# Gated attention and quantised FFN on one core: tiles of two heads by eight batches, weights rounded once and taken by Sign, written-out first and last stages

## The chip, the cores and the metric

One NeuronCore of a Trainium2 chip runs the whole program. The time is device microseconds of one execution, as the median of three; lower is better.

## What is computed

The reference, cut to what matters (16 batches, 256 rows of 512; L = 512, heads of 8 rows, so 32 heads):

```python
k_ = v_ = ctx;  q_ = layernorm(x)                       # (B, H, 8, L)
kv = einsum('bhil,bhjl->bijhl', k_, v_)
out = irfft(rfft(kv, 2L) * rfft(ssm_kernel, 2L))[..., :L] + kv * D   # a causal convolution along L
x = x + tanh(g_xattn) * einsum('bijhl,bhil->bjhl', out, q_)
h = silu(bit_linear(layernorm(x), w_gate)) * bit_linear(layernorm(x), w_up)     # (.., 2048)
x = x + tanh(g_ffn) * bit_linear(rms_norm(h, ln_weight), w_down)
# bit_linear: rows quantised to 8 bits, weights to -1, 0, 1: clip(round(w / mean|w|), -1, 1)
```

## The kernel before, in words

The work is cut into 16 groups of 4 heads and 8 batches. A group has two tiles of 128 rows (before: 4 batches by all 4 heads each). For each of its four heads u, GpSimd forms the 36 pair products (`products`), ScalarE and GpSimd split them into a high and a low part (`split_hi`, `split_lo`), TensorE convolves them with Toeplitz blocks of the head's kernel in 30 matmuls of 288 columns, in two halves of 15 (`conv`, L469), all into the one PSUM tile `y_ps`; VectorE multiplies `y_ps` by q (`multiply`, L782 to L805) and adds up over i (`add_up`, L816). `conv` of the next head waits for that multiplication. Then the tile is turned back (`turn_back`), the residual added, the row normalised and rounded (`residual`, `centre`, `round_x`), turned (`turn_x`), and multiplied by the gate and up weights in 8 chunks of a group (`gate`, `up`, L445; `silu`, `gated`, `square`, `weigh`, `maximum`), and last by the down weights (`round_h`, `turn_h`, `take_h`, `down` L430, `finish` L942). All turns of rows share one PSUM bank, `t_ps`, whose order of use is the table `BANK_USES`.

Below, "a half" is one call of `conv`; a group has eight of them.

Each engine runs its own fixed list: a software pipeline of stages (`run_stages`), in which stage n works on groups n to n-5; stages -2 to 6 are unrolled, then a loop of two stages a turn, then unrolled stages again. The weights are prepared inside the first stages (`if s.num == ...`): 12 chunks of 1 MB are loaded into memory that is still free, ScalarE sums |w| (`sum_weight` L534), TensorE totals (`total` L353), VectorE makes the scale (`scale_weight`), GpSimd rounds by adding a large constant (`round_weight` L1031), VectorE narrows to bf16 and clips above (`narrow_weight` L732), TensorE turns 16 blocks a chunk in bf16 (`turn_weight` L369), VectorE clips below and writes float16 (`take_weight` L746). SyncE issues all DMAs in one fixed order, and waits there for buffers to come free. The convolution's kernel rows are split on VectorE (`split_kernel`), stored to DRAM (`store_kernel`), and read back as Toeplitz rows (`load_toep` L278).

## Time and profile before

| | |
|---|---|
| median of 3 | 784.38 us (783.3 to 785.27) |
| the profiled execution's own time | 784.63 us |
| its span, first to last instruction | 782.8 us |
| busy: PE / DVE / ACT / POOL | 703.8 / 660.1 / 535.1 / 581.0 us |
| mean granted TensorE clock | 0.97 |
| first convolution matmul | 54.5 us |

In the profile PE is TensorE's matmuls and PEld its weight loads, DVE is VectorE, ACT ScalarE, POOL GpSimd, SPq SyncE's DMA queue. Matmuls overlap in the records, so a group's busy time is more than its share of the path; starts of neighbouring groups give the cadence.

### The profile page before, as it was taken

How to read it: one execution, taken by the hardware profiler on the slowest of the kernel's cores; microseconds unless marked ns; L12 is line 12 of the kernel's file. 1: busy time of each engine (PE TensorE's matmuls, PEld its weight loads, DVE VectorE, ACT ScalarE, POOL GpSimd, SP SyncE). 2: the span in 40 equal slices, each digit the busy share in tenths (PEclk: the TensorE clock that was granted, in tenths of full speed). 3: DMA queues.
4: the chain of work that ended last, by engine and by line, in shares of the span. 5: the costliest groups of instructions: out<-in, count | busy, mean ns of one | idle time of the engine just before them, and what ended most of it. 6: DMA issues, size and time to landing. Idle time of an engine off the chain costs nothing.

```text
span 782.8 us, 15173 instructions
## 1 busy us (share of the span) xinstructions
PE 703.8 (90%) x4678; PEld 510.4 (65%) x4678; DVE 660.1 (84%) x1556; ACT 535.1 (68%) x916; POOL 581.0 (74%) x537
## 2 busy tenths in 40 slices
PE   0257568999999999999999999999999999999985
PEld 0247566677777777777777767777777677775442
DVE  0469879999998989898999999998989898999761
ACT  5445416586777786868787776777777868766882
POOL 0697576898879788878787878888787878773550
PEclk9958879999999999999999999999999999999998
DMA  7736614352534434253534342423344243331101
GB/s 283 206 113 207 220 45 117 75 141 53 126 85 117 100 96 121 71 130 70 131 71 129 73 128 68 128 77 119 95 105 110 74 130 74 75 80 43 28 16 39
DMA packets 39774, 81.55 MB, mean 104 GB/s; under 512 B 2128, under 2 KB 2128, under 8 KB 39088
## 3 DMA queue, kind: packets, MB, share of 16 engines
q1 hardware_dynamic: 39728, 80.98, 39.1%
q8 instruction: 24, 0.39, 0.2%
q14 instruction: 22, 0.18, 0.1%
HBM read 72.42 MB, written 8.55 MB: 103 GB/s over the span
## 4 chain that ended last, share of the span: by engine, by line
PE 79%; DVE 8%; DMA 8%; SPq 2%; issue 2%; ACT 1%; DVEq 0%; ACTq 0%
PE y_ps L469 30%; PE d_ps L430 14%; PE u_ps L445 13%; PE g_ps L445 13%; DMA toep<-kernel_rows 5%; PE t_ps L420 4%; PE t_ps L378 3%; DMA ctx_rows<-in_ctx_dram 2%; DVE oT L816 2%; PE t_ps L401 2%; DVE prod L782 1%; PE t_ps L410 1%; DVE h L732 1%; ACT hT L574 1%; DVE prod L797 1%
## 5 line engine op out<-in xcount | busy, mean ns | idle before, releaser
L469 PE MATMUL y_ps<-kv_hi,toep 128*128 128x288 f32 x1280 | 295.4, 311 | 17.0 <-DVE prod L805 9.3
L469 PEld LDWEIGHTS y_ps<-kv_hi,toep 128*128 128x128 f32 x1280 | 218.0, 193 | 24.8 <-issue 19.6
L1068 POOL TENSOR_TENSOR h<-h,wln 128x512 f32<-128x512 f32 x128 | 164.4, 1287 | 87.0 <-ACT sq_junk L627 87.0
L469 PE MATMUL y_ps<-kv_lo,toep 128*128 128x288 f32 x640 | 192.2, 300 | 0.0
L1092 POOL TENSOR_TENSOR kv_lo<-kv,kv_hi 128x1152 fp32r<-128x1152 f32 x64 | 170.9, 2670 | 3.8 <-ACT kv_hi L645 3.8
L816 DVE TENSOR_REDUCE oT<-prod 128x256 f32<-128x2048 f32 x64 | 146.0, 2282 | 0.1
L445 PE MATMUL g_ps<-wg,xT 128*128 128x512 f16 x512 | 131.8, 380 | 1.3 <-ACT h L637 1.3
L445 PE MATMUL u_ps<-wu,xT 128*128 128x512 f16 x512 | 131.9, 380 | 0.3
L469 PEld LDWEIGHTS y_ps<-kv_lo,toep 128*128 128x128 f32 x640 | 123.7, 193 | 1.1
L430 PE MATMUL d_ps<-wd,hT 128*128 128x512 f16 x512 | 122.4, 383 | 2.2 <-ACT hT L574 2.2
L637 ACT ACTIVATE h<-g_ps,g_scale 128x512 f32<-128x512 f32 x128 | 88.0, 687 | 53.1 <-PE g_ps L445 53.0
L1080 POOL TENSOR_TENSOR kv<-kT 128x1024 f32<-128x1024 f32 x64 | 122.5, 1915 | 1.2
L878 DVE TENSOR_TENSOR h<-u_ps,h 128x512 f32<-128x512 f32 x128 | 88.0, 687 | 30.2 <-PE u_ps L445 27.5
L782 DVE TENSOR_TENSOR prod<-y_ps,qT 128x512 f32<-128x512 f32 x128 | 81.9, 682 | 24.4 <-PE y_ps L469 24.4
L645 ACT ACTIVATE kv_hi<-kv 128x1152 fp32r<-128x1152 f32 x64 | 74.5, 1164 | 19.5 <-PE y_ps L469 15.4
L884 DVE TENSOR_REDUCE h_mx<-h 128x1 f32<-128x512 f32 x128 | 82.8, 676 | 3.4 <-POOL h L1068 3.4
L430 PEld LDWEIGHTS d_ps<-wd,hT 128*128 128x128 f16 x512 | 49.1, 99 | 55.6 <-ACT hT L574 2.8
L627 ACT ACTIVATE sq_junk<-h 128x512 f16<-128x512 f32 x128 | 80.6, 629 | 0.1
L445 PEld LDWEIGHTS g_ps<-wg,xT 128*128 128x128 f16 x512 | 47.3, 98 | 50.9 <-ACT h L637 2.8
L445 PEld LDWEIGHTS u_ps<-wu,xT 128*128 128x128 f16 x512 | 44.4, 98 | 43.8 <-DVE h L878 1.8
L574 ACT ACTIVATE hT<-t_ps 128x1024 f16<-128x1024 f16 x64 | 64.9, 1014 | 4.0 <-PE t_ps L420 3.9
L616 ACT ACTIVATE h<-h,h_qs 128x2048 f32<-128x2048 f32 x32 | 63.9, 1997 | 1.9 <-DVE h_qs L933 1.9
(120 smaller groups left out, 988.7 us busy)
## 6 DMA issues: line engine op xcount, KB each, us to landing
toep<-kernel_rows SPq DMA_DIRECT2D x64, 512.0 KB, 5.7
q_rows<-in_x_dram SPq DMA_DIRECT2D x32, 256.0 KB
ctx_rows<-in_ctx_dram SPq DMA_DIRECT2D x32, 256.0 KB
res_rows<-in_x_dram SPq DMA_DIRECT2D x32, 256.0 KB
out_dram<-out_rows SPq DMA_DIRECT2D x32, 256.0 KB
h<-in_L_ffn_w_up_dram SPq DMA_DIRECT2D x3, 1024.0 KB, 18.0
h<-in_L_ffn_w_down_dram SPq DMA_DIRECT2D x3, 1024.0 KB, 8.6
wu<-in_L_ffn_w_gate_dram SPq DMA_DIRECT2D x2, 1024.0 KB, 6.6
```

The costliest lines, as they stand in the source:

```text
L430: last = nc.tensor.matmul(d_ps[:], hT[:, n, :], wd[:, n, :], start=(n == 0), stop=(n == IB - 1))
L445: last = nc.tensor.matmul(ps[:], xT[t][:, n, :], w[:, n, c * L:(c + 1) * L], start=(n == 0), stop=(n == KB - 1))
L469: last = nc.tensor.matmul(dst, r[:, part, (NB - 1 - d) * P:(NB - d) * P], data[:, c:c + w], start=(d == 0 and m == 0), stop=(d == k and m ...
L627: nc.scalar.activation(junk[:], h_tile(s, lag, t)[:, c * L:(c + 1) * L], ACT.Square, accum_out=h_ss[:, t, c:c + 1]).then_inc(sq_done, 1)
L637: nc.scalar.activation(h_tile(s, lag, t)[:, c * L:(c + 1) * L], g_ps[:], ACT.Silu, scale=g_scale[:, s.par(lag), t, :]).then_inc(silu_done, 1)
L782: nc.vector.tensor_tensor(win(prod, pair * half, [o, LB], [1, 2], [2, HD]), win(y_ps, 2 * HD * half, [YB, LB], [HD, 2], [1, HD]), win(q, a ...
L816: nc.vector.tensor_reduce(out=dst, in_=win(prod, 0, [2, LB * HD], [LB * 2 * HD, HD // 2], [1, 2]), axis=AX.XY, op=ALU.add).then_inc(red_do ...
L878: nc.vector.tensor_tensor(part, u_ps[:], part, ALU.mult).then_inc(a_done, 1)
L884: nc.vector.tensor_reduce(out=h_mx[:, t, c:c + 1], in_=h_tile(s, lag, t)[:, c * L:(c + 1) * L], axis=AX.X, op=ALU.max, apply_absolute_valu ...
L1068: nc.gpsimd.tensor_tensor(part, part, wln[:, c * L:(c + 1) * L], ALU.mult).then_inc(b_done, 1)
L1080: nc.gpsimd.tensor_tensor(win(dst, 0, [PAIRS, LB], [HD, 4], [1, HD]), win(k, u * EXT, [w, LB], [0, 4], [1, HD]), win(k, u * EXT, [w, LB], ...
L1092: nc.gpsimd.tensor_tensor(kv_lo[u % 2][:], kv[u % 2][:], kv_hi[u % 2][:].bitcast(F32), ALU.subtract).then_inc(lo_done, 1)
```

## The change

- A tile is now 2 heads by all 8 batches, so it can be turned back after two heads instead of four; `kT`, `qT` and `oT` are split by tile, and k and q are copied as one run of elements.
- Weights: VectorE (gate, up) or GpSimd (down) rounds a chunk once; TensorE turns the float32 chunk, four blocks into one bank, 48 batches in all; ScalarE writes the float16 weight by Sign of (value minus the constant). `narrow_weight` and the VectorE `take_weight` are gone. The down weights go through one bank, `d_ps`; two of their chunks are loaded twice (2 MB more).
- The first stages (before stage 5) and what follows stage 16 are written out on every engine (`fill`, `drain`), and the order within a stage is another one. The stages between keep a stage's form, the loop is stages 6 to 13.

```diff
--- before.py
+++ after.py
-GH, GB, TB = 4, 8, 4
+GH, GB, TH = 4, 8, 2
 GROUPS = (H // GH) * (B // GB)
-TILES = GB // TB
-GROWS = GH * HD
+TILES = GH // TH
...
-FIRST, FIRST_FULL, LAST_FULL, LAST = -2, 7, GROUPS - 1 - 1, GROUPS - 1 + 5
+FIRST, FIRST_FULL, LAST_FULL, LAST = 5, 6, 13, 16
...
+        early = [w[:].rearrange("p a b -> p (a b)").bitcast(F32)[:, i * I:(i + 1) * I] for w in (wu, wd) for i in range(2)]
+        late = [rows[:] for rows in h]
+        w_buf = [early, late, late[2:] + early[2:]]
+        again = late[2:]
...
+        def rounded_rows(w, c):
+            return again[c - 2] if w == 2 and c >= 2 else w_buf[w][c]
+
+        def weight_bank(w, part):
+            return (g_ps, u_ps)[part % 2] if w < 2 else d_ps
+
+        def weight_home(w, c, part):
+            if w < 2:
+                return (wg, wu)[w][:, part:part + 1, c * L:(c + 1) * L]
+            return wd[:, 4 * part:4 * part + 4, c * P:(c + 1) * P]
+
         def dram_rows(d, s, lag, t):
...
 
-                    sp.wait_ge(w_turned, 2 * (4 * (w - 1) + c) + 2)
+                    sp.wait_ge(w_turned, (12, 16, 28, 32)[k])
...
+            def reload_weight(w, c):
+
+
+                sp.wait_ge(w_turned, 36 + 4 * (c - 2))
+                sp.dma_start(again[c - 2], A["w_down"].rearrange("(c p) n -> c p n", p=P)[c]).then_inc(w_in[w][c], 16)
...
+            def fill():
+
+                load_kernel(); load_ctx(G[0], 0, 0); load_ctx(G[0], 0, 1); load_q(G[0], 0, 0); load_q(G[0], 0, 1)
+                store_kernel(); load_weight(0, 0); load_toep(G[0], 0, 0); load_toep(G[0], 0, 1); load_weight(0, 1)
+                load_weight(0, 2); load_weight(0, 3); load_ctx(G[1], 0, 0); load_toep(G[0], 0, 2); load_gates()
+                load_toep(G[0], 0, 3); load_residual(G[0], 0, 0); load_q(G[1], 0, 0); load_weight(1, 0)
+                load_ctx(G[1], 0, 1); load_q(G[1], 0, 1); load_toep(G[1], 0, 0); load_weight(1, 1); load_weight(1, 2)
+                load_toep(G[1], 0, 1); load_residual(G[0], 0, 1); load_weight(1, 3); load_ctx(G[2], 0, 0)
...
-            def turn_weight(w, c):
-
-
-                pe.wait_ge(w_narrowed, 4 * w + c + 1)
-                narrow = w_buf[w][c].bitcast(BF16)
-                for half in range(2):
-
-                    wait(pe, w_taken, 2 * (4 * w + c) + half - 1)
-                    bank_w = (g_ps, u_ps)[half][:].bitcast(BF16)
-                    for q in range(8):
-
-                        at = (q % 4) * L + (2 * half + q // 4) * P if w < 2 else (8 * half + q) * P
-                        at += at // (I // 2) * (I // 2)
-                        last = nc.tensor.transpose(bank_w[:, q * P:(q + 1) * P], narrow[:, at:at + P], ident_bf)
-                    last.then_inc(w_turned, 1)
+            def turn_weight(w, c, part):
+
+
+                pe.wait_ge(w_rounded[w], c + 1)
+
+                wait(pe, w_taken, order(w, c, part) - (1 if w < 2 else 0))
+                rows = rounded_rows(w, c)
+                for q in range(4):
+                    at = q * L + part * P if w < 2 else (4 * part + q) * P
+                    last = nc.tensor.transpose(weight_bank(w, part)[:, q * P:(q + 1) * P], rows[:, at:at + P], ident[:])
+                last.then_inc(w_turned, 1)
...
-                    wait(pe, red_done, s.count(GH, lag, GH))
+                    pe.wait_ge(red_done, s.count(GH, lag, TH * (t + 1)))
                     for n in range(NB):
-                        src = oT[s.par(lag)][:, n, TB * t:TB * (t + 1), :].rearrange("p b r -> p (b r)")
+                        src = of_tile(oT, s, lag, t)[:, n].rearrange("p b r -> p (b r)")
...
+                        if s.turn is None and s.num - lag == 0 and t == 0:
+
+                            pe.wait_ge(w_taken, 48)
...
-                        pe.wait_ge(w_taken, 24)
+                        pe.wait_ge(w_taken, 32)
...
+            def fill():
+
+                turn_k(G[0], 0, 0); turn_k(G[0], 0, 1); turn_q(G[0], 0, 0); turn_q(G[0], 0, 1); conv(G[0], 0, 0)
+                conv(G[0], 0, 1); conv(G[0], 0, 2); conv(G[0], 0, 3); turn_k(G[1], 0, 0); total(0); conv(G[0], 0, 4)
+                turn_weight(0, 0, 0); turn_weight(0, 0, 1); conv(G[0], 0, 5); turn_weight(0, 0, 2)
+                turn_weight(0, 0, 3); turn_weight(0, 1, 0); turn_back(G[0], 0, 0); turn_weight(0, 1, 1)
+                turn_weight(0, 1, 2); conv(G[0], 0, 6); turn_k(G[1], 0, 1); conv(G[0], 0, 7); turn_weight(0, 1, 3)
...
+                conv(G[1], 0, 7); turn_weight(1, 2, 2); turn_weight(1, 2, 3); turn_x(G[0], 0, 0); turn_weight(1, 3, 0)
+                turn_weight(1, 3, 1); turn_weight(1, 3, 2); turn_weight(1, 3, 3); conv(G[2], 0, 0); gate(G[0], 0, 0)
+                turn_q(G[2], 0, 0); conv(G[2], 0, 1); up(G[0], 0, 0); gate(G[0], 0, 1); up(G[0], 0, 1); total(2)
+                gate(G[0], 0, 2); up(G[0], 0, 2); turn_x(G[0], 0, 1); gate(G[0], 0, 3); up(G[0], 0, 3)
+                turn_weight(2, 0, 0); turn_k(G[3], 0, 0); gate(G[0], 0, 4); turn_weight(2, 0, 1); up(G[0], 0, 4)
...
+                turn_k(s, 1, 1); gate(s, 4, 4); down(s, 5, 0, 1); up(s, 4, 4); gate(s, 4, 5); turn_back(s, 3, 0)
+                conv(s, 2, 2); turn_h(s, 5, 1, 0); up(s, 4, 5); conv(s, 2, 3); turn_h(s, 5, 1, 1); down(s, 5, 1, 0)
+                gate(s, 4, 6); turn_q(s, 1, 0); down(s, 5, 1, 1); turn_back(s, 3, 1); conv(s, 2, 4); up(s, 4, 6)
+                conv(s, 2, 5); turn_x(s, 3, 0); gate(s, 4, 7); up(s, 4, 7); turn_q(s, 1, 1); gate(s, 3, 0)
+                conv(s, 2, 6); up(s, 3, 0); conv(s, 2, 7); turn_h(s, 4, 0, 0); gate(s, 3, 1); up(s, 3, 1)
+                turn_h(s, 4, 0, 1); gate(s, 3, 2); down(s, 4, 0, 0); turn_k(s, 0, 0); conv(s, 1, 0); up(s, 3, 2)
+                turn_x(s, 3, 1); gate(s, 3, 3); up(s, 3, 3); conv(s, 1, 1)
...
-            def take_in(dst, ext, t):
-
-                n = TB * GH
-                src = t_ps[:].rearrange("p (l a i) -> p l a i", l=NB, i=HD)
-                base = t * n * ext
-                nc.scalar.activation(win(dst, base, [GB * GH * ext, NB], [ext, n], [1, HD]), src, ACT.Copy)
-                nc.scalar.activation(win(dst, base + HD, [GB * GH * ext, NB], [ext, n], [1, ext - HD]),
-                                     src[:, :, :, 0:ext - HD], ACT.Copy).then_inc(bank_taken, 1)
+                                         accum_out=sums[:, 8 * w + 2 * k + half:8 * w + 2 * k + half + 1]).then_inc(w_summed, 1)
+
+            def take_weight(w, c, part):
+
+                act.wait_ge(w_turned, order(w, c, part) + 1)
+                home = weight_home(w, c, part)
+                nc.scalar.activation(home, weight_bank(w, part)[:].rearrange("p (a b) -> p a b", b=home.shape[-1]), ACT.Sign,
+                                     bias=neg_magic[:]).then_inc(w_taken, 1)
+
+            def take_in(dst):
+
+                src = t_ps[:].rearrange("p (n i) -> p n i", i=HD)
+                nc.scalar.activation(win(dst, 0, [EXT, LB * TH], [1, HD]), src, ACT.Copy)
+                nc.scalar.activation(win(dst, HD, [EXT, LB * TH], [1, EXT - HD]), src[:, :, 0:EXT - HD],
+                                     ACT.Copy).then_inc(bank_taken, 1)
 
...
+            def fill():
+
+                take_k(G[0], 0, 0); take_k(G[0], 0, 1); split_hi(G[0], 0, 0); normalise(G[0], 0, 0)
+                normalise(G[0], 0, 1); take_q(G[0], 0, 0); take_q(G[0], 0, 1); sum_weight(0, 0); split_hi(G[0], 0, 1)
+                split_hi(G[0], 0, 2); sum_weight(0, 1); sum_weight(0, 2); sum_weight(0, 3); split_hi(G[0], 0, 3)
+                take_k(G[1], 0, 0); take_weight(0, 0, 0); take_weight(0, 0, 1); gate_tanh(); take_weight(0, 0, 2)
+                take_weight(0, 0, 3); take_weight(0, 1, 0); split_hi(G[1], 0, 0); take_weight(0, 1, 1)
...
-            def narrow_weight(w, c):
-
-
-                dve.wait_ge(w_rounded, 4 * w + c + 1)
-                halves = lambda a: a.rearrange("p (h x) -> p h x", h=2)
-                nc.vector.tensor_scalar(halves(w_buf[w][c].bitcast(BF16))[:, :, 0:I // 2], halves(w_buf[w][c]),
-                                        MAGIC, 1.0, ALU.subtract, ALU.min).then_inc(w_narrowed, 1)
-
-            def take_weight(w, c):
-
-                for half in range(2):
-                    dve.wait_ge(w_turned, 2 * (4 * w + c) + half + 1)
-                    bank_w = (g_ps, u_ps)[half][:].bitcast(BF16)
-                    if w < 2:
-                        dst = (wg, wu)[w][:, 2 * half:2 * half + 2, c * L:(c + 1) * L]
-                        src = bank_w.rearrange("p (a b) -> p a b", b=L)
-                    else:
-                        dst = wd[:, 8 * half:8 * half + 8, c * P:(c + 1) * P]
-                        src = bank_w.rearrange("p (a b) -> p a b", b=P)
-                    nc.vector.tensor_scalar(dst, src, -1.0, None, ALU.max).then_inc(w_taken, 1)
+            def round_weight(w, c):
+
+
+                dve.wait_ge(w_scale, w + 1)
+                dve.wait_ge(w_summed, 8 * (w + 1))
+                nc.vector.tensor_scalar(w_buf[w][c], w_buf[w][c], w_inv[:, w:w + 1], MAGIC, ALU.mult,
+                                        ALU.add).then_inc(w_rounded[w], 1)
...
+            def fill():
+
+                split_kernel(); front_stats(G[0], 0, 0); front_mean(G[0], 0, 0); front_stats(G[0], 0, 1)
+                front_mean(G[0], 0, 1); front_bias(G[0], 0, 0); front_bias(G[0], 0, 1); multiply(G[0], 0, 0)
+                add_up(G[0], 0, 0); multiply(G[0], 0, 1); scale_weight(0); round_weight(0, 0); add_up(G[0], 0, 1)
+                round_weight(0, 1); multiply(G[0], 0, 2); front_stats(G[1], 0, 0); residual(G[0], 0, 0)
+                front_mean(G[1], 0, 0); add_up(G[0], 0, 2); front_bias(G[1], 0, 0); row_mean(G[0], 0, 0)
+                round_weight(0, 2); multiply(G[0], 0, 3); add_up(G[0], 0, 3); front_stats(G[1], 0, 1)
+                round_weight(0, 3); multiply(G[1], 0, 0); residual(G[0], 0, 1); front_mean(G[1], 0, 1)
+                row_mean(G[0], 0, 1); row_maximum(G[0], 0, 0); add_up(G[1], 0, 0); row_maximum(G[0], 0, 1)
+                multiply(G[1], 0, 1); front_bias(G[1], 0, 1); scale_weight(1); round_weight(1, 0); add_up(G[1], 0, 1)
+                round_weight(1, 1); row_clip(G[0], 0, 0); row_invert(G[0], 0, 0); multiply(G[1], 0, 2)
+                row_scale(G[0], 0, 0); round_weight(1, 2); residual(G[1], 0, 0); front_stats(G[2], 0, 0)
+                round_weight(1, 3); row_mean(G[1], 0, 0); front_mean(G[2], 0, 0); add_up(G[1], 0, 2)
...
-                nc.gpsimd.tensor_scalar(w_buf[w][c], w_buf[w][c], w_inv[:, w:w + 1], MAGIC, ALU.mult, ALU.add).then_inc(w_rounded, 1)
+                if c >= 2:
+                    pool.wait_ge(w_in[w][c], 32)
+                rows = rounded_rows(w, c)
+                nc.gpsimd.tensor_scalar(rows, rows, w_inv[:, w:w + 1], MAGIC, ALU.mult, ALU.add).then_inc(w_rounded[w], 1)```

What the change does to the order is shown at three places.

VectorE, first rounding of weights. Before (narrowing L732 and taking L746; no attention work had been done yet):

```order
11 L732 TENSOR_SCALAR wu<-wu 128x2x1024 x2
12 L746 TENSOR_SCALAR wg<-g_ps 128x2x512
13 L746 TENSOR_SCALAR wg<-u_ps 128x2x512
14 L759 BN_AGGR f_mv<-f_st 128x2
15 L765 TENSOR_SCALAR f_nb<-f_mv,f_rs 128x1
16 L732 TENSOR_SCALAR wd<-wd 128x2x1024 x2
```

Now (L829 rounds, L902 adds up, L867 begins the multiplication by q):

```order
24 L816 TENSOR_REDUCE w_tot<-d_ps 128x1
25 L817 TENSOR_SCALAR w_mean<-w_tot 128x1
26 L818 RECIPROCAL w_inv<-w_mean 128x1
27 L819 TENSOR_SCALAR consts<-w_mean 128x1
28 L829 TENSOR_SCALAR wu<-wu,w_inv 128x2048
29 L902 TENSOR_REDUCE oT<-prod 128x32x8
30 L829 TENSOR_SCALAR wu<-wu,w_inv 128x2048
31 L867 TENSOR_TENSOR prod<-y_ps,qT 128x32x2x8 x2
```

Two heads of the first group are now multiplied ahead of the first weight work, and each rounding stands between two attention instructions.

ScalarE, in the first stages (L599 is the Sign; L605 and L606 take k; L582 and L583 are the two gates' tanh; L711 is `split_hi`):

```order
17 L605 ACTIVATE kT<-t_ps 128x64x8
18 L606 ACTIVATE kT<-t_ps 128x64x4
19 L599 ACTIVATE wg<-g_ps,neg_magic 128x512
20 L599 ACTIVATE wg<-u_ps,neg_magic 128x512
21 L582 ACTIVATE consts<-gates 128x1
22 L583 ACTIVATE tg<-gates 128x1
23 L599 ACTIVATE wg<-g_ps,neg_magic 128x512
24 L599 ACTIVATE wg<-u_ps,neg_magic 128x512
25 L599 ACTIVATE wg<-g_ps,neg_magic 128x512
26 L711 ACTIVATE kv_hi<-kv 128x1152
```

Before, ScalarE had no such instruction; its first rows were the table and the sums of all gate weights:

```order
1 L534 ACT_TABLE_LOAD
2 L534 ACTIVATE out_rows,sums<-wu 128x1024 x4
3 L534 ACTIVATE out_rows,sums<-wd 128x1024 x4
4 L534 ACTIVATE out_rows,sums<-x 128x1024 x2
5 L542 ACTIVATE kT<-t_ps 128x4x16x8
```

Both programs hold two table loads in all, one at ScalarE's first activation and one at its first silu.

TensorE, a later stage, the shortest stretch between the last half of one head and the first half of the next. Before (L445 gate and up, L420 turn h, L378 turn q):

```order
628 L445 MATMUL g_ps<-wg,xT 128x512 x4
629 L420 MATMUL t_ps<-ident,h 128x128 x8
630 L445 MATMUL u_ps<-wu,xT 128x512 x4
631 L445 MATMUL g_ps<-wg,xT 128x512 x4
632 L378 MATMUL t_ps<-ident,q_rev 128x128 x4
```

Now (L445 turns x, L483 gate and up, L413 turns q):

```order
440 L445 MATMUL t_ps<-ident,xc 128x128 x4
441 L483 MATMUL g_ps<-wg,xT 128x512 x4
442 L483 MATMUL u_ps<-wu,xT 128x512 x4
443 L413 MATMUL t_ps<-ident,q_rev 128x128 x4
444 L483 MATMUL g_ps<-wg,xT 128x512 x4
```

The stretch has lost a turn of h (eight blocks) and gained one of x (four blocks).

## Rows read from the trace of the kernel before

**Rows 1.** The page, part 1: busy us (share of the span) and instructions.

```profile
PE 703.8 (90%) x4678; PEld 510.4 (65%) x4678; DVE 660.1 (84%) x1556; ACT 535.1 (68%) x916; POOL 581.0 (74%) x537
```

**Rows 2.** Busy us by stretch: PE, PEld, DVE, ACT, POOL, then PEclk, DMA share, GB/s.

```profile
0.00:20.00 20.00, 0.56 (x2) 0.50 (x2) 1.89 (x7) 10.47 (x17) 1.80 (x14) 1.00 0.77 279
...
126.60:160.00 33.40, 30.32 (x189) 21.74 (x188) 30.24 (x77) 21.13 (x40) 25.14 (x26) 1.00 0.40 100
160.00:200.00 40.00, 39.65 (x271) 29.25 (x270) 38.68 (x95) 31.97 (x57) 35.34 (x33) 1.00 0.38 96
199.50:241.40 41.90, 41.90 (x282) 30.38 (x280) 38.16 (x95) 31.41 (x56) 33.93 (x33) 1.00 0.42 101
```

**Rows 3.** The chain of waits in order of time: start us, us, what.

```profile
41.24 13.14 DMA toep<-kernel_rows
...
95.70 6.53 PE y_ps L469 x30
...
102.25 1.29 DVE prod L782 x2
...
105.04 2.33 DVE h L732
...
199.51 1.74 PE d_ps L430 x8
201.47 2.04 PE y_ps L469 x15
...
659.52 1.74 PE d_ps L430 x8
```

**Rows 4.** TensorE's timeline: start us, us, engine line op out<-in xcount.

```profile
54.51 0.58 PE L469 MATMUL y_ps<-kv_hi,toep 128*128 128x288 f32 x1 [2.92 <-DMA toep<-kernel_rows]
...
62.41 0.61 PE L369 MATMUL g_ps<-sq_junk,h 128*128 128x128 bf16 x8
62.86 0.61 PE L369 MATMUL u_ps<-sq_junk,h 128*128 128x128 bf16 x8
...
126.62 1.03 PE L445 MATMUL g_ps<-wg,xT 128*128 128x512 f16 x4
...
375.51 0.60 PE L401 MATMUL t_ps<-ident,oT 128*128 128x128 f32 x4
375.95 1.03 PE L445 MATMUL g_ps<-wg,xT 128*128 128x512 f16 x4
```

**Rows 5.** Line L732, the narrowing: duration ns min/median/max, first and last start.

```profile
L732 DVE TENSOR_SCALAR h<-h x6: 2027/2503/3529, 52.8 to 111.7; 128x2048 bf16<-128x2048 f32 x6
L732 DVE TENSOR_SCALAR wu<-wu x2: 1206/2040/2873, 26.4 to 29.2; 128x2048 bf16<-128x2048 f32 x2
L732 DVE TENSOR_SCALAR wd<-wd x2: 1472/2124/2777, 37.8 to 40.5; 128x2048 bf16<-128x2048 f32 x2
L732 DVE TENSOR_SCALAR x<-x x2: 2522/2721/2920, 48.8 to 95.5; 128x2048 bf16<-128x2048 f32 x2
```

**Rows 6.** Groups by line: busy us, mean ns, idle before; last, a DMA issue of the page.

```profile
L1092 POOL TENSOR_TENSOR kv_lo<-kv,kv_hi 128x1152 fp32r<-128x1152 f32 x64 | 170.9, 2670 | 3.8 <-ACT kv_hi L645 3.8
L816 DVE TENSOR_REDUCE oT<-prod 128x256 f32<-128x2048 f32 x64 | 146.0, 2282 | 0.1
L884 DVE TENSOR_REDUCE h_mx<-h 128x1 f32<-128x512 f32 x128 | 82.8, 676 | 3.4 <-POOL h L1068 3.4
L542 ACT ACTIVATE kT<-t_ps 128x512 f32<-128x512 f32 x32 | 19.1, 597 | 60.5 <-PE t_ps L378 60.5
...
toep<-kernel_rows SPq DMA_DIRECT2D x64, 512.0 KB, 5.7
```

**Rows 7.** The timeline's end, TensorE and VectorE.

```profile
759.68 0.61 PE L420 MATMUL t_ps<-ident,h 128*128 128x128 f16 x8
...
771.68 3.63 PE L430 MATMUL d_ps<-wd,hT 128*128 128x512 f16 x16 [1.12 <-ACT hT L574]
775.35 0.75 DVE L942 SCALAR_TENSOR_TENSOR out_rows<-d_ps,d_scale,x 128x512 f32<-128x512 f32 x1 [6.17 <-PE d_ps L430]
```

637 lines of the change are left out of this document (341 added, 296 removed).

## The prediction

> **What bounds the kernel now.** The page's first part comes first: TensorE is busy for 703.8 of 782.8 us, VectorE for 660.1 [rows 1]. An average over unlike stages says little, so the busy time by stretch is next. From 160 us on TensorE is full (39.65 of 40, then 41.90 of 41.90 us) and nobody else is: VectorE 38.16, ScalarE 31.41, GpSimd 33.93 of 41.90 [rows 2]. The first 20 us hold 0.56 us of TensorE work. The chain of waits then gives the length of a stage in the full part: the same eight down matmuls start at 199.51 and, 11 stages later, at 659.52, so a stage (one group's work) takes 41.82 us [rows 3]. Last, TensorE's timeline gives two marks in the start-up: the first convolution matmul at 54.51 us, released by a Toeplitz DMA that the chain shows at 13.14 us from issue to landing, and the first gate matmul of group 0 at 126.62 us [rows 3, 4]. So there are two regions: a start-up in which TensorE mostly waits, and a rest in which its own work is the time.
>
> **TensorE's work.** 16 groups at 41.82 are 669.1 us. The weights add 24 batches of eight bf16 blocks in the old kernel, at 0.45 us (62.41 to 62.86), 10.8 us; in the new one 48 batches of four float32 blocks. Such a batch stands in the trace already, where oT is turned: 375.51 to 375.95, 0.44 us [rows 4]. That is 21.1 us. So the work grows from 679.9 to 690.2 us, all of it on the engine that sets the end. The Trainium skill, FP8 and Floating Point Precision, section TensorE Precision Notes, says that true FP32 takes four passes through the array. By it a float32 block would cost four times a bf16 block, and the sum would be 22 us higher; the row of a float32 turn shows two times.
>
> Up to the first gate matmul the old kernel has done 14 halves at 2.02 us (28.3; 1.99 to 2.04 in the chain), its 24 batches (10.8) and 13 turns of rows at 0.44 with one short one (5.9), 45.0 us [rows 3, 4]. That leaves 634.9, and the last down matmul ends at 775.3 [rows 7]: 648.7 us. Hence everything behind the first gate loses only 13.8 us. Of these 6.7 lie at the very end: from 760.3 to 775.3 there are 15.0 us with 8.3 us of turns and down matmuls, the rest are waits for hT and matmuls at the lower of the two clock levels [rows 7]. The other 7.1 are spread. **The question is therefore when the new kernel reaches its first gate matmul, T.** By then it has done more: 17 halves (34.3), 32 batches (14.1), 5.9 of row turns, 54.3 us; 635.9 remain.
>
> **The start.** Kernel rows are loaded first, split, stored, read back: three transfers in a row. In this trace a Toeplitz read takes 5.7 us in the median and the last store about 6.7 (from 776.1, where the last VectorE instruction ends, to the span's end) [rows 6, 7]. Three at 5.7 and some 1.5 us of splitting are 19 us; under half of that is the lower bound, since the loads are small and the queue is empty. I take 16 us for the first convolution, against 54.5; bounds 12 and 20. Its products and splits (GpSimd 2.67 us and more) run beside it. What stands behind: ctx and x of group 0 now go ahead of all weights on SyncE's queue, and each Toeplitz read waits there for a convolution, with the next weights behind it. At 279 GB/s [rows 2] the 20 MB that are wanted before T (10 weight chunks of 1 MB, 10 Toeplitz reads of 0.5, 15 tiles of rows of 0.25) take 71 us, under the 96 below, so I price DMAs at nothing beyond the start; rival B pays if that cover is thin.
>
> **From there to T VectorE paces.** A head's convolution in the cold state takes 6.53 us [rows 3], so VectorE begins to multiply at 22.5. Then, in order:
> - 8 multiplications at 2.8 (102.25 to 105.04 in the chain, the cadence of all eight instructions) 22.4 [rows 3]
> - 7 reductions at 2.28: 16.0 [rows 6]
> - 8 roundings of 2048 float32, which the trace shows only on GpSimd. The nearest VectorE row is the narrowing of the same 2048 elements: 1.21 us at best, 3.53 at worst, over all twelve 2.40 on average (6 at 2.50, 2 each at 2.04, 2.12, 2.72) [rows 5]. I take 2.40, 19.2, since GpSimd will be about as busy beside it; 1.21 and 3.53 are the bounds. The spread is what the Trainium skill, SBUF, State Buffer, section Who interferes with whom, calls a lock on a port shared with GpSimd, held for a whole instruction. By it alone a rounding could cost 1.21 plus a whole 2.67 us `split_lo`, 31 us for eight.
> - three statistics, three residuals, two row maxima, two weight scales and the small ones, 9.3 (0.68 to 0.75 each for the large, as L884 [rows 6]; some 3.6 for scales and small ones, an estimate).
>
> Together 66.9 us. VectorE ran 0.905 and 0.967 full in the two stretches behind 126.6 us [rows 2]; with 0.94 it is 71.1 us. T is 22.5 + 71.1 + 2.2 for the half that stands ahead of the gate: **95.8 us**, 31 earlier than now.
>
> **What lies beside other work.** The narrowings and the takes leave VectorE. ScalarE gains 48 Signs at about 0.60 (k's copy of the same 128x512 out of PSUM [rows 6]), 28.7 us; by T it has, with sums and k, q, split copies, some 78 us of work in 96 (an estimate from 31.41 us a stage [rows 2] for the attention's share), so they hide, but each batch of turns now waits for a Sign; without that cover they cost what B says. The order shows no further table load. GpSimd loses 8 roundings. The loop is priced at 41.82 as before: its shortest stretch between two heads was 3.50 us (gate, h, up, gate, q) and is 3.26 (x, gate, up, q, gate), against 2.8 for a multiplication. That cover is thin. Smaller tiles free k, q and oT earlier; TensorE being full, that gives nothing. Behind T I take 9 us of spread loss for the old 7.1, for the 16 batches through the one bank `d_ps`, and 6.7 at the end, unchanged.
>
> **The sum.** 95.8 + 635.9 + 9 + 6.7 = 747.4 for the last down matmul; 7.5 for the last store (775.3 to 782.8 now) gives a span of 754.9. The profiled execution took 784.63 with a span of 782.8, 1.8 more: **756.7, say 757 us**, against 784.63 there and a median of 784.38, which is the same within 0.03%. No change means within 0.3%, about what a measurement of this kernel can tell.
>
> **The rivals.**
> - B, the start-up is dearer: roundings at 3.53 (+9.0) and VectorE only 0.85 full, since turns wait for Signs behind sums on ScalarE, or a Toeplitz read comes late behind weights, as at 41.24 now. 75.9 / 0.85 = 89.3, T = 114.0, time 775. For it: ScalarE and the queue are loaded at once. Against it: bank pairs let two batches run ahead.
> - C, it is cheaper: roundings at 1.21 (57.3), 0.97 full, T = 83.8, and 3 us of spread loss: 739. For it, VectorE's 0.967 above; against it, GpSimd is at work there.
> - D, **slower**: in the loop VectorE comes to the third head's multiplication late. If one reduction and one gated product (2.28 + 0.68) stand between it and its data, less the 0.3 us left of the 3.26 after 2.8 and the handing over, TensorE waits 2.7 us a stage. Over the 11 stages from stage 5 on that eats 30 us, 787; this is the point from which it decides. Against it: VectorE has 3.7 us free a stage and the gated product ahead needs an `up` that stands just before that convolution's second half.
> - E, float32 turns of weights cost twice what turns of rows do, +21 us: 778. The row is the same form, so a hundredth. It is also what four passes would give.
> - F, Sign doesn't fit beside silu and tables are reloaded: excluded by the order, two loads in both.
>
> **How the numbers follow.** Forecast 0.55 (its own range 745 to 768), B 0.22, C 0.15, D 0.04, E 0.01, and 0.03 that losses cancel the gain within 0.3%. The range is 740 to 777: below lies about half of C, above D, the same and a third of B. Faster 0.93, same 0.03, slower 0.04.
>
> **What would show it.** First convolution at 12 to 20 us, first gate matmul near 96, VectorE over 0.9 busy from 25 us to there. L829 with a mean near 2.4 and a spread like L732's; L599 near 0.60. The stage still 41.82, TensorE 41.9 of 41.9 in the loop. The end as now, 15 us from the last turn of h to the last down matmul. I am wrong if the stage grew, if T is right and the time isn't (then the spread loss behind it is what I mis-sized), or if TensorE waits for DMAs before T.

## The result and the profile after

The changed kernel takes 737.01 us in the median of four executions (735.94 to 737.82), the kernel before beside it on the same chip 784.83 (783.3 to 787.34): a ratio of 0.9387, 95% interval 0.9358 to 0.9416. The forecast was 757 with a range down to 740, so the direction was right and the gain was larger than forecast, 6.1% for 3.5%. The profiled execution took 735.94 us, with a span of 733.9 and a mean granted clock of 0.998 (0.970 before).

Busy time and instructions of the changed kernel, page part 1, against [rows 1]:

```profile
PE 699.2 (95%) x4678; PEld 508.0 (69%) x4678; DVE 642.4 (88%) x1528; ACT 566.2 (77%) x964; POOL 559.5 (76%) x529
```

Its busy us by stretch, in the columns of [rows 2]:

```profile
0.00:20.00 20.00, 7.30 (x29) 6.16 (x30) 3.62 (x9) 9.36 (x15) 11.66 (x23) 1.00 0.73 204
20.00:40.00 20.00, 13.49 (x94) 12.75 (x94) 14.51 (x24) 12.50 (x23) 15.16 (x10) 1.00 0.91 246
40.00:60.00 20.00, 16.41 (x124) 14.65 (x122) 19.93 (x34) 17.28 (x30) 11.59 (x9) 1.00 0.98 280
60.00:80.00 20.00, 17.40 (x133) 16.25 (x134) 19.36 (x44) 19.89 (x34) 14.68 (x11) 1.00 0.81 252
80.00:100.00 20.00, 18.19 (x122) 13.09 (x120) 13.87 (x30) 19.27 (x34) 10.06 (x12) 1.00 0.72 197
219.10:260.80 41.70, 41.70 (x282) 30.22 (x280) 38.93 (x95) 31.70 (x55) 33.92 (x33) 1.00 0.41 102
```

The reader should see three things. TensorE works from the first stretch on (7.30 us by 20 us, where it had 0.56). VectorE is full from 40 us, as forecast, but from 60 us ScalarE is full as well. In the last stretch ahead of the first gate matmul, all three are close to full:

```profile
74.00:87.40 13.40, 12.24 (x95) 10.39 (x93) 13.30 (x30) 13.10 (x25) 6.80 (x6) 1.00 0.52 156
```

VectorE has no gap from 80 us to T; its 13.87 of 20 in the row from 80 us comes from what lies behind. And the stretch of one stage is TensorE's alone, 41.70 of 41.70.

The marks of [rows 3] in the changed kernel's chain of waits (start us, us, what), eight stages apart:

```profile
219.10 1.73 PE d_ps L468 x8
...
552.71 1.73 PE d_ps L468 x8
```

(552.71 - 219.10) / 8 = 41.70 us a stage, for 41.82. TensorE's timeline, against [rows 4] and the end in [rows 7] (start us, us, engine line op):

```profile
16.76 0.59 PE L507 MATMUL y_ps<-kv_hi,toep 128*128 128x288 f32 x1
...
73.41 0.60 PE L404 MATMUL g_ps<-ident,h 128*128 128x128 f32 x4
73.84 0.60 PE L404 MATMUL u_ps<-ident,h 128*128 128x128 f32 x4
...
89.47 1.04 PE L483 MATMUL g_ps<-wg,xT 128*128 128x512 f16 x4
...
717.24 0.61 PE L455 MATMUL t_ps<-ident,h 128*128 128x128 f16 x8
718.96 0.62 PE L455 MATMUL t_ps<-ident,h 128*128 128x128 f16 x8 [1.12 <-ACT hT L637]
719.42 3.62 PE L468 MATMUL d_ps<-wd,hT 128*128 128x512 f16 x16
722.87 0.61 PE L455 MATMUL t_ps<-ident,h 128*128 128x128 f16 x8
724.60 0.62 PE L455 MATMUL t_ps<-ident,h 128*128 128x128 f16 x8 [1.12 <-ACT hT L637]
725.06 3.62 PE L468 MATMUL d_ps<-wd,hT 128*128 128x512 f16 x16
...
728.71 0.75 DVE L1027 SCALAR_TENSOR_TENSOR out_rows<-d_ps,d_scale,x 128x512 f32<-128x512 f32 x1 [4.89 <-PE d_ps L468]
```

The first convolution starts at 16.76 us, the first gate matmul of group 0 (T) at 89.47, a batch of float32 turns has the forecast cadence of 0.43 to 0.44. Line L829, the eight roundings, the successor of [rows 5]:

```profile
L829 DVE TENSOR_SCALAR h<-h,w_inv x4: 1277/1284/2541, 68.6 to 79.4; 128x2048 f32<-128x2048 f32 x4
L829 DVE TENSOR_SCALAR wu<-wu,w_inv x2: 2979/2992/3006, 33.9 to 39.0; 128x2048 f32<-128x2048 f32 x2
L829 DVE TENSOR_SCALAR wd<-wd,w_inv x2: 1531/1949/2367, 48.3 to 56.3; 128x2048 f32<-128x2048 f32 x2
```

Where the 48.9 us of span went, in four stretches of the two traces:

| stretch | before | after | difference |
|---|---|---|---|
| start to T | 126.6 | 89.5 | -37.1 |
| T to the first gate matmul of group 14 | 578.2 | 577.2 | -1.0 |
| from there to the end of the last down matmul | 70.4 | 62.0 | -8.4 |
| last down matmul to the span's end | 7.5 | 5.2 | -2.3 |

From the first convolution to T both take about the same, 126.62 - 54.51 = 72.1 us and 89.47 - 16.76 = 72.7. So at T the whole gain is the earlier start, though the changed kernel does more ahead of T. The mark of group 14 needs a caution: the written-out end has another order, and of the 8.4 us in the third row 2.6 are work that now stands ahead of the mark (eight down matmuls, a turn of h and one of oT). Over the second and third row together it takes 9.4 us less for about the same work.

What was open: whether one engine sets T, what the start owes to loads and what to the order, and where the 8.4 us at the end came from.

### The profile page after: what moved, and what is told of

Same layout as the page of the kernel before. It is cut to its first block, busy times and chain, and to the rows that moved or that the text cites. A ratio compares the mean times of both kernels' runs of the same rounds, so it can differ in the third digit from the quotient of the medians.

```text
span 733.9 us, 15265 instructions
## 1 busy us (share of the span) xinstructions
PE 699.2 (95%) x4678; PEld 508.0 (69%) x4678; DVE 642.4 (88%) x1528; ACT 566.2 (77%) x964; POOL 559.5 (76%) x529
## 4 chain that ended last, share of the span: by engine, by line
PE 90%; ACT 4%; DVE 3%; issue 1%; DMA 1%; POOL 0%; SPq 0%; DVEq 0%; POOLq 0%; ACTq 0%
PE y_ps L507 34%; PE d_ps L468 15%; PE u_ps L483 15%; PE g_ps L483 15%; PE t_ps L455 4%; PE t_ps L413 4%; PE t_ps L436 2%; PE d_ps L404 1%; DVE prod L867 1%; PE t_ps L445 1%; ACT wu L599 1%; ACT out_rows L592 1%; DMA ctx_rows<-in_ctx_dram 1%; DVE prod L882 0%; DVE oT L902 0%
## 5 line engine op out<-in xcount | busy, mean ns | idle before, releaser
L507 PE MATMUL y_ps<-kv_hi,toep 128*128 128x288 f32 x1280 | 290.8, 308 | 7.4 <-DVE prod L890 7.4
L1204 POOL TENSOR_TENSOR kv_lo<-kv,kv_hi 128x1152 fp32r<-128x1152 f32 x64 | 172.1, 2689 | 74.4 <-ACT kv_hi L711 74.4
L507 PEld LDWEIGHTS y_ps<-kv_hi,toep 128*128 128x128 f32 x1280 | 213.3, 189 | 18.8 <-issue 12.7
L507 PE MATMUL y_ps<-kv_lo,toep 128*128 128x288 f32 x640 | 189.4, 296 | 0.0
L1180 POOL TENSOR_TENSOR h<-h,wln 128x512 f32<-128x512 f32 x128 | 162.1, 1284 | 20.4 <-ACT sq_junk L690 20.4
L902 DVE TENSOR_REDUCE oT<-prod 128x256 f32<-128x2048 f32 x64 | 145.8, 2278 | 0.1
L483 PE MATMUL g_ps<-wg,xT 128*128 128x512 f16 x512 | 131.5, 379 | 0.9 <-ACT h L703 0.9
L483 PE MATMUL u_ps<-wu,xT 128*128 128x512 f16 x512 | 131.9, 380 | 0.0
L1193 POOL TENSOR_TENSOR kv<-kT 128x1024 f32<-128x1024 f32 x64 | 122.7, 1917 | 10.2 <-ACT kT L606 10.1
L507 PEld LDWEIGHTS y_ps<-kv_lo,toep 128*128 128x128 f32 x640 | 121.4, 190 | 1.3
L468 PE MATMUL d_ps<-wd,hT 128*128 128x512 f16 x512 | 120.6, 379 | 0.0
L637 ACT ACTIVATE hT<-t_ps 128x1024 f16<-128x1024 f16 x64 | 65.4, 1022 | 45.5 <-PE t_ps L455 45.4
L867 DVE TENSOR_TENSOR prod<-y_ps,qT 128x512 f32<-128x512 f32 x128 | 82.1, 684 | 13.5 <-PE y_ps L507 13.0
L468 PEld LDWEIGHTS d_ps<-wd,hT 128*128 128x128 f16 x512 | 49.3, 98 | 53.5
L483 PEld LDWEIGHTS u_ps<-wu,xT 128*128 128x128 f16 x512 | 45.7, 98 | 49.5 <-DVE h L963 4.2
L711 ACT ACTIVATE kv_hi<-kv 128x1152 fp32r<-128x1152 f32 x64 | 74.5, 1164 | 2.6 <-PE y_ps L507 1.9
L483 PEld LDWEIGHTS g_ps<-wg,xT 128*128 128x128 f16 x512 | 47.1, 98 | 41.1 <-ACT h L703 2.2
## 6 DMA issues: line engine op xcount, KB each, us to landing
toep<-kernel_rows SPq DMA_DIRECT2D x64, 512.0 KB, 5.3
```

Source lines behind the costliest of these rows:

```text
L468: last = nc.tensor.matmul(d_ps[:], hT[:, n, :], wd[:, n, :], start=(n == 0), stop=(n == IB - 1))
L483: last = nc.tensor.matmul(ps[:], xT[t][:, n, :], w[:, n, c * L:(c + 1) * L], start=(n == 0), stop=(n == KB - 1))
L507: last = nc.tensor.matmul(dst, r[:, part, (NB - 1 - d) * P:(NB - d) * P], data[:, c:c + w], start=(d == 0 and m == 0), stop=(d == k and m ...
L867: nc.vector.tensor_tensor(win(prod, pair * half, [o, LB], [1, 2], [2, HD]), win(y_ps, 2 * HD * half, [YB, LB], [HD, 2], [1, HD]), win(q, a ...
L902: nc.vector.tensor_reduce(out=dst, in_=win(prod, 0, [2, LB * HD], [LB * 2 * HD, HD // 2], [1, 2]), axis=AX.XY, op=ALU.add).then_inc(red_do ...
L1180: nc.gpsimd.tensor_tensor(part, part, wln[:, c * L:(c + 1) * L], ALU.mult).then_inc(b_done, 1)
```

## Experiments

Unless the text says otherwise the changed kernel (median 737.01) is what is edited. T is read from each run's profiled execution, times are medians. The changed kernel itself was run again as 12 and 15. Its three profiles have T at 89.47, 93.84 and 94.24, and behind T its execution took 646.4 to 646.5 us more in each. So the time of an execution without a profile gives its T (time less 646.4, an estimate); the first profile is the fastest of its four executions.

**1. Half of VectorE's roundings.**

```diff
-nc.vector.tensor_scalar(w_buf[w][c], w_buf[w][c], w_inv...
+nc.vector.tensor_scalar(w_buf[w][c][:, 0:I // 2], w_buf[w][c][:, 0:I // 2], w_inv...
```

> The changed kernel, but each of VectorE's eight roundings takes only the first 1024 of 2048 elements (half of the gate and up weights is left unrounded). Theory S: ScalarE sets the last 20 us before the first gate matmul of group 0 (T, now 89.5 us), since from 60 us on it has no gap and VectorE has one behind 88 us. Then some 8 us less work on VectorE moves T by 0 to 3 us: T 86 to 89, time 734 to 737. Theory V, that of the prediction: VectorE paces all of it; T falls by the whole 8 us to 81 or 82 and the time to 729.

735.78 us (735.71 to 736.12), T 89.32. The numbers are theory S's, but the cut was smaller than I wrote. A free rounding went from 1.28 to 0.74 us, but those beside a GpSimd instruction still took 2.99, 2.47 and 2.49: 13.0 us for eight, where the full ones took 16.3. The cut is 3.3 us and not 8. This profile also has 3.4 us at half clock at 26.9 us, which the changed kernel's first profile has not, and that can hide up to 1.7 us of T. So run 1 excludes a gain of 8, not VectorE.

**2. Half of ScalarE's sums.**

```diff
-w_buf[w][c][:, half * (I // 2):(half + 1) * (I // 2)], ACT.Abs,
+w_buf[w][c][:, half * (I // 2):half * (I // 2) + I // 4], ACT.Abs,
```

> The changed kernel, but each of the 24 sums of |w| on ScalarE takes 512 instead of 1024 elements (half of every sum is left out). A sum costs ScalarE 1.24 us now and would cost about 0.7. Theory S (ScalarE sets T from 60 us on): 12 of the sums lie behind 45 us and ahead of T, so T falls by 4 to 6 us, to 83.5 to 85.5, the first silu comes another 1 us earlier, time 729 to 732. Theory V (VectorE paces): T stays within 1 us of 89.5, time 735 to 737.

734.81 us (734.61 to 738.66), T 88.93, again with 3.4 us at half clock at 26.0. T moved by 0.5 us, by 2.2 at most with the clock allowed for, where 4 to 6 were expected: theory S, ScalarE alone, falls.

**3. Both cuts.**

> The changed kernel with both earlier cuts together: VectorE's eight roundings take 1024 of 2048 elements, ScalarE's sums 512 of 1024 (half of the gate and up weights is unrounded, half of every sum left out). Each cut alone moved T, the first gate matmul, by under 0.6 us. Theory P: VectorE's list and ScalarE's list are about equally long up to T, so each alone is covered by the other; together T falls by 3 to 6 us to 83.5 to 86.5, time 730 to 733. Rival R: neither list sets T but a third thing that both cuts leave alone (the DMA queue, busy to 0.98 in 40 to 60 us, or the loop of convolution and multiplication through the one y_ps): T 88 to 89.5, time 734 to 736.

T 86.38, 3.1 us earlier, between two profiles without a stretch at half clock. That is in theory P's range, but this profile is the fastest of four executions (732.22 to 737.37). Their median is 735.12, above P's 730 to 733 and inside rival R's 734 to 736, and no lower than with the sums alone cut (734.81). By the estimate above the median T is near 89 in all three runs, against 91.5 over the changed kernel's sixteen executions (median 737.9, see 15). The ratios to before, 0.9391, 0.9394 and 0.9367, aren't apart either. So neither P nor R is shown or excluded. The chain of waits of the changed kernel's first profile has something of each (start us, us, what):

```profile
36.76 2.27 DVE oT L902
39.03 0.99 DVE wu L829
...
53.56 4.24 PE y_ps L507 x30
57.83 1.29 DVE prod L867 x2
...
60.80 4.25 PE y_ps L507 x30
65.07 1.29 DVE prod L867 x2
...
74.63 0.68 ACT wu L599
```

From 53.56 to 68.03 us it is R's second form alone, the loop of convolution and multiplication through the one `y_ps`, at 7.24 us a head. Other heads take 7.3 to 11.4 us, with reductions and roundings of VectorE in the chain, and from 74 us on it is mostly ScalarE. No run changed that loop.

**4. Weights turned twice.**

```diff
-                for q in range(4):
+                for q in list(range(4)) * 2:
```

> The changed kernel, but each of the 48 batches of turned weights is turned twice in a row: 48 x 0.44 = 21.1 us more TensorE work, 32 batches (14.1 us) of it ahead of T, 16 (7.0 us) behind it. If TensorE has room ahead of T (34.9 us of loss there) and none behind, the time grows by the 7.0 and by at most half of the 14.1: 744 to 751. Rival, the accounting of the prediction: every added us of TensorE work is in the time, 757 to 758. Second rival: the 16 batches behind T hide too, below 742.

749.27 us, ratio to before 0.9559 (0.9534 to 0.9583), 12.3 us more. T is 96.63, 7.2 later for 14.1 us of work; from T to the last down matmul 6.4 us are added for 7.0. Work of TensorE behind T is paid nearly in full. Ahead of T it is up to half: 7.2 is against the earliest of the three profiles, and the medians, 12.3 us less 6.4, give 5.9. The stretch 40 to 60 us is then full on TensorE:

```profile
40.00:60.00 20.00, 20.00 (x168) 19.80 (x166) 19.96 (x29) 16.71 (x31) 11.04 (x9) 1.00 0.93 272
```

It had 16.41 us in the changed kernel, so the third limit is TensorE itself, less than 4 us in 20 away. The Trainium skill, FP8 and Floating Point Precision, section TensorE Precision Notes, says that true FP32 takes four passes; here a batch of four float32 blocks takes 0.44 us where eight bf16 blocks took 0.45 [rows 4], two times a block. The measurement decides against four.

**5. The end in the order of a stage.**

```diff
-FIRST, FIRST_FULL, LAST_FULL, LAST = 5, 6, 13, 16
+FIRST, FIRST_FULL, LAST_FULL, LAST = 5, 6, 13, 20
-DRAIN_USES = [...]
+DRAIN_USES = []
...
-            drain()
```

> The changed kernel, but what follows stage 16 runs in the order of a stage (stages 17 to 20 of the same list) instead of the written-out drain. Theory W: the written-out end is what took about 6 us of loss away behind the first gate matmul of group 15 (8.5 us of loss there before, 3.1 after), so the time goes back up by 4 to 7 us, to 741 to 744, with a group of TensorE waits near the end. Rival: the loss went with the new tile and the granted clock (half of full speed for 3.4 us in the end of the kernel before, full speed now), and the time stays at 736 to 738.

744.17 us (742.52 to 744.74), ratio 0.949 (0.9464 to 0.9516): 7.2 us back. From group 14's first gate matmul to the end of the last down matmul it takes 69.8 us, the 70.4 of the kernel before, against 62.0. TensorE's timeline of this run shows the same two costs as [rows 7]:

```profile
726.05 0.94 PE L448 MATMUL t_ps<-ident,h 128*128 128x128 f16 x8 [2.07 <-ACT hT L609]
726.78 5.02 PE L461 MATMUL d_ps<-wd,hT 128*128 128x512 f16 x16
731.63 0.61 PE L448 MATMUL t_ps<-ident,h 128*128 128x128 f16 x8
733.36 0.62 PE L448 MATMUL t_ps<-ident,h 128*128 128x128 f16 x8 [1.12 <-ACT hT L609]
733.82 3.62 PE L461 MATMUL d_ps<-wd,hT 128*128 128x512 f16 x16
```

Sixteen down matmuls take 5.02 us for 3.62, since the granted clock is at half (1.2 of 2.4 GHz) for 3.4 us from 726.2 on. The kernel before had, in the same place:

```profile
761.41 0.62 PE L420 MATMUL t_ps<-ident,h 128*128 128x128 f16 x8 [1.12 <-ACT hT L574]
763.15 5.24 PE L430 MATMUL d_ps<-wd,hT 128*128 128x512 f16 x16 [1.12 <-ACT hT L574]
```

In the written-out order two of the waits for hT are left (718.96 and 724.60 us), TensorE is idle for 2.2 us of this stretch where it is for 6.2 here, and the clock doesn't fall before the last matmul. From T to the last down matmul it takes 646.6 us, for 639.2. Theory W holds. The last stretch, down to the span's end, is 5.2 us here as well, so the order didn't shorten that; the new tile's stores could be the cause, and that wasn't tried.

**6. The kernel before, its kernel rows loaded first.**

```diff
-                    load_weight(0, 0); load_weight(0, 1); load_weight(0, 2)
+                    load_small(); store_kernel(); load_weight(0, 0); load_weight(0, 1); load_weight(0, 2)
...
-                    store_kernel()
+                    load_toep(G0, 0, 0); load_toep(G0, 0, 1)
```

> The kernel before, but SyncE loads the convolution's kernel rows first, stores the split rows ahead of the weights, and reads the first two Toeplitz tiles at the end of stage -1. Theory O: the order on the engines is what holds the first convolution once the loads are early, since four chunks of turned weights stand ahead of it on TensorE (the fourth was turned near 53 us of 54.5): first convolution at 50 to 54 us, time 779 to 784. Rival L: the late Toeplitz landing alone held the start, first convolution near 20 us, T earlier by 25 to 30 us, time 754 to 760.

789.49 us, slower than before by a ratio of 1.0055 (1.0037 to 1.0074); the first convolution at 59.5 us. Both theories missed. The chain of waits says why:

```profile
20.46 19.64 DMA ctx_rows<-in_ctx_dram
...
47.99 10.62 DMA ctx_rows<-in_ctx_dram
...
59.83 3.39 PE y_ps L472 x15
```

ctx stands behind five weight chunks in the queue and lands after 19.6 us; all that TensorE does ahead of the convolution waits for it, and for group 1's ctx after that. In this order of the queue an early kernel is worth nothing.

**7. The changed kernel, its gate weights loaded first.**

```diff
-                load_kernel(); load_ctx(G[0], 0, 0); load_ctx(G[0], 0, 1); ...
-                store_kernel(); load_weight(0, 0); ...
+                load_weight(0, 0); load_weight(0, 1); load_weight(0, 2); load_weight(0, 3); load_kernel()
+                load_ctx(G[0], 0, 0); load_ctx(G[0], 0, 1); ... store_kernel(); ...
```

> The changed kernel, but SyncE loads the four gate chunks (4 MB) ahead of the convolution's kernel rows, ctx and x, as the kernel before does; all engines keep their written order. In the kernel before the kernel rows landed at about 17 us behind 4 MB, against 5 us now, so the first convolution should come at 31 to 36 us (16.8 now). Theory D: from the first convolution to T, the first gate matmul of group 0, both kernels take the same 72 us (54.51 to 126.62 and 16.76 to 89.47), so the start is the whole gain at T, and T shifts with the first convolution within 2 us: T 103 to 109, time 751 to 757. Rival: the lists of VectorE and ScalarE have slack behind a late convolution (weights then come early), T shifts by half or less, time under 746.

748.02 us, ratio 0.9533 (0.95 to 0.9566). The first convolution comes at 26.97, 10.2 us later (I had expected 15 or more). T at 102.09 is 12.6 later than in the first profile and the time 11.0; against the changed kernel on the same chip (run 12) it is 8.3 and 8.9. Either way the delay of the first convolution goes through to the end nearly whole, as theory D says, though not within the 2 us at T against the first profile. T and time lie just below D's ranges, since the first convolution came earlier than I had put it. The load order is worth some 9 to 12 of the 37 us.

**8. VectorE takes the gate and up weights again.**

```diff
+            def take_weight(w, c, part):        # on VectorE, ahead of what waits for TensorE behind it
+                dve.wait_ge(w_turned, order(w, c, part) + 1)
+                nc.vector.tensor_scalar(home, bank, MAGIC, 1.0, ALU.subtract, ALU.min).then_inc(w_taken, 1)
```

> The changed kernel, but VectorE and not ScalarE takes the 32 turned batches of the gate and up weights (subtract the constant, min with 1; the clip below -1 is left out, so the values of a few weights differ). A take of the kernel before costs VectorE about 0.68 us. Theory: VectorE is 61.2 of 64.2 us busy from the first multiplication to T, so 32 x 0.68 = 21.8 us more go straight into T: T 106 to 112, time 753 to 760. Rival: since halving VectorE's roundings alone moved nothing, VectorE has more room than its busy share shows, and ScalarE gains 22 us; T up by under 12 us, time under 749.

779.27 us (778.47 to 780.89), T 129.87: 40 us later than in the first profile and 36 later than in run 12 on the same chip, far more than its 21.8 us of work explain. The direction is theory's, the size is not. Three stretches of this run:

```profile
40.00:60.00 20.00, 12.99 (x84) 12.15 (x82) 19.02 (x31) 6.60 (x12) 7.45 (x7) 0.83 0.62 203
60.00:80.00 20.00, 12.19 (x69) 12.02 (x70) 14.22 (x26) 9.20 (x16) 12.27 (x10) 0.77 0.62 167
80.00:100.00 20.00, 12.80 (x81) 11.78 (x80) 18.96 (x37) 11.23 (x20) 7.58 (x5) 0.88 0.62 175
```

No engine is full all through. TensorE and VectorE now wait for each other in turn: a batch of turns waits until VectorE has done a 2.3 us reduction and takes the bank (the waits of the two banks are 14.0 and 8.8 us between 40 and 130 us), VectorE then waits for the convolution behind it, and the granted clock falls seven times behind 40 us. The order was not tuned for this, so 42 us (40 against run 12) is an upper bound for what the Sign on ScalarE brings in this start.

**9. and 10. Sums on VectorE; and the silu table early.**

```diff
 # 9: ScalarE's list
-...; sum_weight(2, 2); silu(G[0], 0, 0); sum_weight(2, 3)
+...; silu(G[0], 0, 0)
 # 9: VectorE's list, sums by tensor_reduce of |w|
-row_maximum(G[1], 0, 0); gated(G[0], 0, 0); gated(G[0], 0, 1)
+row_maximum(G[1], 0, 0); sum_weight(2, 2); gated(G[0], 0, 0); sum_weight(2, 3); gated(G[0], 0, 1)
 # 10: as 9, and behind the two tanh
+                nc.scalar.activation(junk[:, 0:1], neg_magic[:], ACT.Silu)
```

> The changed kernel, but the sums of |w| of the last two down chunks (four of 24) are taken by VectorE, which has gaps of 3.2 and 2.1 us at 91 to 97 us, and not by ScalarE, where they stand around the first silus (4.9 us at 90.1 to 96.6). If ScalarE's list sets the first silus (93.77 us now, after a table load), the first silu starts 2.3 us earlier, and the gate matmul of group 1 comes 1.5 to 3 us earlier than 122.75; time 733 to 735. Rival: TensorE's order waits for something else there, under 0.7 us gained, 735.5 to 737.

> As sums_on_vector, and a silu of one column right behind the two tanh, so that the table that the first silu needs (1.28 us at 92.47) is loaded at about 37 us, where ScalarE waits for TensorE. If the load counts on the path, another 1 to 1.3 us earlier than sums_on_vector, 732 to 734. Rival: tables come back and forth (an Abs or Sign behind the silu reloads), then later than sums_on_vector by 1.3 us or more.

737.92 and 737.3 us. From T to group 1's first gate matmul both take 33.1 us, the changed kernel 33.3. The rival of 9 holds: of 3 us nothing is left but 0.2. In 10 the table was loaded early and never again, and the first silu follows its gate matmul at once; yet the next product waits for VectorE's sum (columns: start us, us, engine line op):

```profile
93.24 2.46 DVE L819 TENSOR_REDUCE sums<-h 128x1 f32<-128x1024 f32 x2
95.90 0.69 DVE L974 TENSOR_TENSOR h<-u_ps,h 128x512 f32<-128x512 f32 x1 [0.19 <-PE u_ps L483]
```

The wait went from one engine to the other.

**11. and 12. TensorE kept busy, and the changed kernel again.**

```diff
+            def idle_turns(n):
+                for _ in range(n):
+                    nc.tensor.transpose(u_ps[:, 0:P], ident[:], ident[:])
...
-turn_k(G[0], 0, 1); turn_q(G[0], 0, 0); turn_q(G[0], 0, 1); ... conv(G[0], 0, 1); conv(G[0], 0, 2)
+turn_k(G[0], 0, 1); idle_turns(12); turn_q(G[0], 0, 0); idle_turns(3); ... conv(G[0], 0, 1); idle_turns(22); ...
```

> The changed kernel with 53 turns of a constant into a bank that is free at that time, put where TensorE waits: 12 and 3 ahead of the first convolution, 22 behind it (a wait of 3.1 us), 8 and 8 around the first total. The first convolution took 6.02 us for 30 matmuls, later ones 4.23, and in five of the eight profiles of the changed kernel and its variants the granted clock falls to half for 3.4 to 13.6 us within 25 to 43 us. If this costs T its time, the first convolution ends 1.5 us earlier, no stretch at half clock is left, T 87 to 88.5 and the time 733.5 to 735.5, with less spread. Rival: T is set by the lists of VectorE and ScalarE whatever the first convolutions take, 736 to 738, or the added turns are late themselves, above 738.

> The changed kernel as it is, beside the variant with added turns on the same chip: 736 to 738 by either theory; T 89 to 92, the later the more of 25 to 43 us TensorE spends at half clock (1.7 us of TensorE work lost for each 3.4 us at half clock).

737.61 us (737.03 to 737.86) with the turns, 739.15 (737.76 to 741.29) without; the ratios to before, 0.9398 (0.9371 to 0.9424) and 0.9422 (0.9393 to 0.945), overlap, so no gain is shown. T was 90.79. The clock still fell, from 15.6 us on for 6.8 us, behind waits of 1.17 and 0.65 us that the added turns didn't fill, and the first convolution came 0.95 us later (17.71) and was as slow as before: the Toeplitz tile landed late, with a wait of 1.15 us. The control tells more: T is 93.84 in the same kernel that had 89.47. Two things differ. The clock is at half from 25.2 to 32.0 us, so the second head's convolution takes longer (6.8 us for 4.2). And VectorE and GpSimd meet otherwise. The changed kernel's first profile:

```profile
71.95 1.28 DVE L829 TENSOR_SCALAR h<-h,w_inv 128x2048 f32<-128x2048 f32 x1
71.98 3.75 POOL L1204 TENSOR_TENSOR kv_lo<-kv,kv_hi 128x1152 fp32r<-128x1152 f32 x1
```

and the control's:

```profile
73.21 3.77 DVE L829 TENSOR_SCALAR h<-h,w_inv 128x2048 f32<-128x2048 f32 x1
73.24 2.65 POOL L1204 TENSOR_TENSOR kv_lo<-kv,kv_hi 128x1152 fp32r<-128x1152 f32 x1
...
80.13 2.67 POOL L1204 TENSOR_TENSOR kv_lo<-kv,kv_hi 128x1152 fp32r<-128x1152 f32 x1 [4.23 <-ACT kv_hi L711]
80.31 3.57 DVE L829 TENSOR_SCALAR h<-h,w_inv 128x2048 f32<-128x2048 f32 x1
```

In these pairs one of the two takes its own time plus most of the other's (1.28 + 2.65 is 3.93). Who waits can't be read from the recorded starts: at 71.95 and at 73.21 the rounding is 0.03 to 0.04 us ahead, and once it goes through and once it waits. What decides it stays open; 2.5 us of VectorE hang on it.

**13. to 15. Roundings with a stride, both edits, and the control.**

```diff
-                nc.vector.tensor_scalar(w_buf[w][c], w_buf[w][c], w_inv...
+                rows = w_buf[w][c].rearrange("p (n a) -> p a n", a=2)
+                nc.vector.tensor_scalar(rows, rows, w_inv...
```

> The changed kernel, but each rounding of VectorE goes over the even elements of its 2048 and then over the odd ones (the same values). In two profiles of the same changed kernel T was 89.5 and 93.8 us, and the roundings that began within 2.7 us of a split_lo of GpSimd took 2.4 to 3.8 us, the others 1.26 to 1.6; where the rounding went first, the split_lo took 3.75 in place of 2.65. Theory L: the fast form of a rounding (2048 elements in 1.28 us) takes turns with GpSimd for a whole instruction; a strided one needs about 2.1 to 2.3 us but waits for nobody: all eight between 2.0 and 2.5 us, sum 16.5 to 18.5 (16.3 and 18.4 in the two profiles), no split_lo over 2.75 us, T 88 to 91, time 735 to 738 with less spread. Rival: the long roundings are the memory's doing and not a turn that is taken: they stay at 3 us and more beside GpSimd, the sum goes over 20 and the time over 739.

> Both edits together: strided roundings and the 53 added turns of kept_busy. If the early stretch at half clock and the collisions with GpSimd are the two things that make T vary between executions (89.5 to 93.8 us), the spread of the times falls under 1 us and the median is at 735 to 737, at or below the best execution of the changed kernel (735.9). Rival: the two lists of VectorE and ScalarE set T in any case, 737 to 738.

> The changed kernel as it is, beside the two variants on the same chip: 736 to 741 as in its ten executions so far, T between 89 and 94.

736.99 (735.79 to 739.06), 735.75 (735.66 to 739.42) and 738.34 us (735.3 to 742.27). The stride did nothing to the instruction; of its eight roundings these two, in VectorE's timeline:

```profile
78.11 1.29 DVE L830 TENSOR_SCALAR h<-h,w_inv 128x2048 f32<-128x2048 f32 x1
80.58 2.54 DVE L830 TENSOR_SCALAR h<-h,w_inv 128x2048 f32<-128x2048 f32 x1
```

So a stride doesn't make a rounding slower and doesn't keep it from waiting, against what theory L took for granted, and the sum of the eight, 16.6 us, isn't over the rival's 20 either. That this sum, T (90.62) and the time lie in theory L's ranges is luck. Run 14 had no stretch at half clock ahead of 732 us, T 88.96 and three of five executions at 735.66 to 735.75, the other two at 739.4; the control spreads over 7 us. Over all its sixteen executions the changed kernel lies between 735.3 and 742.3, with a median of 737.9, the ten of the two kernels with added turns between 735.7 and 739.4, with 737.3. So a better version isn't shown. In the control the first convolution was 2.5 us later (19.25 us), the clock at half for 13.6 us by 45 us, and T 94.24, though its eight roundings took only 14.8 us (18.4 in control 12). So a late T needs no long roundings: 2.5 of its 4.8 us are the late start, and 13.6 us at half clock, up to 6.8 us of TensorE's work, can explain the rest.

## Why the prediction was right in direction and short in size

The sum in the prediction against the profiled execution (us):

| term | predicted | measured |
|---|---|---|
| first convolution | 16 | 16.8 (19.3 in one control) |
| VectorE begins to multiply | 22.5 | 23.2 |
| T | 95.8 | 89.5 (93.8 and 94.2 in two controls) |
| T to the last down matmul's end: work | 635.9 | taken as 635.9 |
| the same: losses, spread | 9 | 0.8 |
| the same: losses, at the very end | 6.7 | 2.5 |
| to the span's end | 7.5 | 5.2 |
| own time less span | 1.8 | 2.1 |
| time | 756.7 | 735.9 |

(From T to the last down matmul 639.2 us were measured. Less the prediction's 635.9 of work, that is 3.3 of losses. The very end is what follows the first of the last group's four turns of h: 15.0 us with 8.3 of work in the kernel before, 717.85 to 728.68, 10.8 us with the same work, now.)

- **The mechanism held in outline.** The start and TensorE's own work make the time. The float32 turns, no further table load, and the full loop are as written. A Sign took 0.69 us in the median (0.67 to 0.73) for a forecast 0.60, and between 74 and 89 us Signs stand in the chain of waits, so there they aren't hidden. Run 7 shows that the first convolution goes through to the end nearly us for us, run 4 that TensorE's work behind T does.
- **The step that failed most is the loss behind T, "9 us of spread loss" and "6.7 at the end, unchanged".** These 15.7 us measured 3.3, so the step was mis-sized by 12.4. I kept the old end and raised the old spread though the change writes a new order for the drain. Run 5, with the old kind of order, has 7.4 us more behind T and so gives most of it back. Of the 6.7 at the very end 4.2 went, mostly two waits of 1.12 us for hT and the half clock (5.24 us for 3.62). The change's part on the drain should have been priced like the start, from its own waits.
- **The first convolution came at the right time in part by luck.** I added up three transfers of kernel rows. Only where the Toeplitz read comes late, as in run 15, do they set it, at 19.25 us. In the first profile the Toeplitz tile is already there and the chain is another one, by ctx, its products and the turns of k and q (start us, us, what):

```profile
1.65 4.29 DMA ctx_rows<-in_ctx_dram
...
9.57 1.89 POOL kv L1193
...
17.11 6.02 PE y_ps L507 x30
```

- **T was mis-sized by 6.3 us, or 2 in the controls (some 4 in the median of the sixteen executions).** VectorE's work from the first multiplication to the gate was 61.2 us, for 66.9: the roundings took 16.3 for 19.2 (mean 2.04 for 2.40), other items 2.8 less. It was 0.95 full, for 0.94. The claim "VectorE paces" isn't shown: it is full from 40 us to T, but ScalarE is from 60 to 98, which my average for it (78 us of work in 96) hid, and the chain of waits goes through the loop of convolution and multiplication. Runs 1 to 3 don't tell these apart, and run 4 shows that TensorE is not far behind. So which of them sets T stays open. The roundings cost less than I took and far more than their bound of 1.21, so rival C had the time about right (739) but neither the reason nor its T of 83.8.
- **The spread loss of 9 was too high.** The 16 batches through the one bank cost no more than their work. A stage is 41.70 us and not 41.82, which over fourteen stages is 1.7 of the 8.2 us. How much of the rest is the written-out end, run 5 says only together with the very end: 7.4 for both. What made the stage 0.12 us shorter, the tile or the order, wasn't tried.
- **The last store** was kept at 7.5 us and takes 5.2. Run 5 excludes the written-out order; the cause stays open.
- **The rivals.** B asked whether ScalarE and the queue are loaded at once. They were, and it cost nothing of that size. D, the loop slipping, didn't appear: TensorE is busy 41.70 of 41.70 us. E fell with the cadence of 0.44, F with the time. The Trainium skill, SBUF, State Buffer, section Who interferes with whom, was cited for 31 us if every rounding met a GpSimd instruction. The traces bear the lock out, but three or four of eight took over 2.3 us, and the sum was 14.8 to 18.4 us in three profiles of the changed kernel.
- **The start, as a whole,** is not the loads alone: put first in the old order they cost 4.5 us against the kernel before on the same chip (run 6), put last in the new one 9 to 11 (run 7). Run 8 shows that the work's place matters, with some 40 us as an upper bound for the Sign on ScalarE. The parts can't be added up: they sum to more than the 37 us, and no run takes the Sign and the loads away together.

## What to carry to other kernels

When a change rewrites the last stages, price the end from its own waits; don't carry the old loss over. Ahead of the steady part, add up the work of every engine in the stretch, not of the busiest only: where several are nearly full, relief for one shows little (runs 1 and 2), and work moved onto one can cost more than itself (run 8: 36 to 40 us for 21.8). And load first what the first instruction of every engine's fixed order needs, all of it: one early operand behind an unchanged queue only delays the rest.

## What the runs showed of the hardware

- A 2048-element rounding of VectorE and a GpSimd instruction beside it take turns: 1.28 us alone, 1.5 to 3.8 where it meets a `split_lo` (2.65 to 2.70) or a product of GpSimd, or 1.28 with the `split_lo` at 3.75. Halving the elements took 0.54 us off a free one and 0.0 to 0.55 off one that collides. A stride of two elements changed neither.
- The same program had T at 89.5, 93.8 and 94.2 us in three executions, with such turns, a first convolution 2.5 us later behind a Toeplitz read, and a granted clock at half (1.2 of 2.4 GHz) for 0, 6.8 and 13.6 us ahead of 45 us differing between them. What TensorE did before each fall was to wait, 3.1 us or so, for a multiplication; the first profile has the same wait (3.06 us ahead of 26.17) and no fall. The first convolution needs 6.0 us for 30 matmuls, later ones 4.2, though the clock row says 1.00 for both; with the turns of run 11 ahead of it, it was as slow, there with the clock row at half.
